# GpSimd's subtraction for the x rows' low part in four instructions, the last null-product addition in two

### What does this kernel compute?

```python
# x: (4, 128, 96, 96)
kv = jnp.einsum('oc,bchw->bohw', qkv_w, x)
kv = _dw3x3(kv, qkv_conv_w)
k, v = jnp.split(kv, 2, axis=1)
q = _ssl(x, conv5_w, conv7_w, conv9_w)      # _dwt2, four 3x3 taps, _idwt2
...
attn = jax.nn.softmax(jnp.einsum('bhdn,bhen->bhde', q, k) * temperature, axis=-1)
```

### What was edited?

`low_x` issues four GpSimd subtractions of one image each (96x384) in place of one of 96x1536, each raising the semaphore by one, and the two waits on that semaphore are scaled by four. In `null_parts` the addition of 96x512 becomes two of 96x256.

```diff
-                    sp.wait_ge(s_xl, i + 1)
+                    sp.wait_ge(s_xl, i * NIMG + NIMG)
...
                 pool.wait_ge(s_xh, i + 1)
-                nc.gpsimd.tensor_tensor(xh[1][:, slot, :, :, :].rearrange("h b c w -> h (b c w)"), xraw[:, slot, :],
-                                        xh[0][:, slot, :, :, :].rearrange("h b c w -> h (b c w)"),
-                                        ALU.subtract).then_inc(s_xl, 1)
+                for im in range(NIMG):
+                    nc.gpsimd.tensor_tensor(xh[1][:, slot, im, :, :].rearrange("h c w -> h (c w)"),
+                                            xraw[:, slot, im * GC * W:(im + 1) * GC * W],
+                                            xh[0][:, slot, im, :, :].rearrange("h c w -> h (c w)"),
+                                            ALU.subtract).then_inc(s_xl, 1)
...
-            ESTEPS = 4 + 4 + 1
+            ESTEPS = 4 + 4 + 2
...
-                nc.gpsimd.tensor_tensor(esum, esum, eprod[:, :, 1, :], ALU.add).then_inc(s_estep, 1)
-                pool.wait_ge(s_estep, base + 9)
+                for side in range(2):
+                    nc.gpsimd.tensor_tensor(esum[:, side * 2:side * 2 + 2, :], esum[:, side * 2:side * 2 + 2, :],
+                                            eprod[:, side * 2:side * 2 + 2, 1, :], ALU.add).then_inc(s_estep, 1)
+                pool.wait_ge(s_estep, base + ESTEPS)
...
-                            pe.wait_ge(s_xl, i + 1)
+                            pe.wait_ge(s_xl, i * NIMG + NIMG)
```

### Where does the old version spend its time?

The page is one execution under the profiler, slowest core; times in us unless marked ns, Lnnn a source line. Parts: engine busy times, 40 slices in busy tenths (PEclk is TensorE's granted clock), DMA queues, the critical chain, the costliest instruction groups (busy, mean ns, idle before and its releaser), DMA issues. The chain is left out here.

```text
span 1510.3 us, 35911 instructions
## 1 busy us (share of the span) xinstructions
PE 1236.3 (82%) x12644; PEld 970.2 (64%) x12644; DVE 1122.9 (74%) x1899; ACT 804.2 (53%) x1382; POOL 242.7 (16%) x241
## 2 busy tenths in 40 slices
PE   1999757889999898998989999863799999799910
PEld 0555447889888788988989988832355555455500
DVE  6777348899999999998999999905676663153384
ACT  0677654656566565665655666401224424766473
POOL 6100021122222222222222213112000000000000
PEclk9999967889899999998998989976799999899965
DMA  9966853434344343443434344035877531000069
GB/s 331 416 274 274 261 136 83 117 80 122 84 122 123 88 130 84 121 128 79 129 89 120 98 108 109 34 131 196 288 266 255 177 102 61 0 0 1 0 239 402
DMA packets 148701, 221.22 MB, mean 146 GB/s; under 512 B 115625, under 2 KB 116789, under 8 KB 144193
## 3 DMA queue, kind: packets, MB, share of 16 engines
q1 hardware_dynamic: 137456, 152.26, 32.9%
q0 software_dynamic: 6480, 47.19, 8.3%
q10 hardware_dynamic: 4608, 19.67, 3.8%
HBM read 131.84 MB, written 87.20 MB: 145 GB/s over the span
## 5 line engine op out<-in xcount | busy, mean ns | idle before, releaser
L879 DVE SCALAR_TENSOR_TENSOR b_value_sum<-b_vin,b_vtaps,b_value_sum 128x576 f32<-128x576 f32 x384 | 309.6, 806 | 0.1
L1602 PE MATMUL b_conv_bank<-b_sign,wsign 128*128 (+1 forms) x1728 | 296.7, 329 | 10.3 <-ACT b_sign L1382 7.7
L835 ACT CAST b_feat<-b_bank 96x400 f16<-96x400 f32 x255 | 124.9, 490 | 266.9 <-PE b_bank L923 266.9
L1602 PEld LDWEIGHTS b_conv_bank<-b_sign,wsign 128*128 128x128 bf16 x1728 | 168.6, 98 | 141.6 <-issue 29.7
L921 PE MATMUL b_bank<-b_tkh,b_kt 96*96 96x100 f16 x1536 | 234.3, 216 | 13.6 <-DVE b_feat L886 11.2
L922 PE MATMUL b_bank<-b_tkl,b_kt 96*96 96x100 f16 x1536 | 233.0, 215 | 0.0
L923 PE MATMUL b_bank<-b_tkh,b_kt 96*96 96x100 f16 x1536 | 232.9, 215 | 0.0
L921 PE MATMUL b_bank<-b_yh,b_tmh 96*96 96x200 f16 x768 | 209.3, 273 | 25.6 <-DVE b_yl L886 12.0
L921 PEld LDWEIGHTS b_bank<-b_tkh,b_kt 96*96 96x96 f16 x1536 | 201.6, 131 | 18.8 <-DVE b_feat L886 15.5
L923 PE MATMUL b_bank<-b_yh,b_tml 96*96 96x200 f16 x768 | 206.8, 269 | 0.0
L922 PE MATMUL b_bank<-b_yl,b_tmh 96*96 96x200 f16 x768 | 206.4, 269 | 0.0
(11 more groups left out here) (211 smaller groups left out, 2440.9 us busy)
## 6 DMA issues: line engine op xcount, KB each, us to landing
b_vin<-value_projection_scratch SPq DMA_DIRECT2D x32, 686.0 KB, 5.5
value_projection_scratch<-b_vout ACTq DMA_DIRECT2D x24, 784.0 KB, 4.6
keys_scratch<-b_khl SPq DMA_DIRECT2D x24, 784.0 KB, 3.5
b_kt<-keys_scratch SPq DMA_DIRECT2D x128, 147.0 KB, 2.8
b_xraw<-in_x SPq DMA_DIRECT2D x128, 144.0 KB, 4.8
values_scratch<-b_vacc SPq DMA_DIRECT2D x32, 576.0 KB, 3.2
b_values<-values_scratch SPq DMA_DIRECT2D x48, 384.0 KB, 3.9
out<-xs SPq DMA_DIRECT2D x25, 576.0 KB, 6.8
```

The lines of the kernel that those rows point to most:

```text
L835: nc.scalar.copy(*target(n, 0, k)).then_inc(s_hi, 1)
L879: nc.vector.scalar_tensor_tensor(whole if t == 8 else part, src, vtaps[:, t:t + 1], whole if t == 1 else part, ALU.mult, ALU.add).then_inc ...
L1602: ins = nc.tensor.matmul(cbank[k % NBK][:, 0:CH].rearrange("p (r c) -> p r c", c=W), p["wsign"][nth // NIMG][:, t * C:(t + 1) * C], padded ...
```

### How long did it take before?

| | value |
|---|---|
| time, median of 3 | 1505.48 us |
| span of the profiled execution | 1510.3 us |
| PE busy | 1236.3 us (82%) |
| VectorE (DVE) busy | 1122.9 us (74%) |
| ScalarE (ACT) busy | 804.2 us (53%) |
| GpSimd (POOL) busy | 242.7 us (16%) |
| `low_x`, line 677, on GpSimd | 32 instructions, 107.2 us, mean 3350 ns |
| the Gram stage's loop | about 210 to 980 us of the span |
| in 210 to 980 us: PE, DVE, POOL busy | 699.96, 727.73, 173.64 us of 770 |

### Did it help?

Run time went down by 3.2%.

The changed kernel takes 1462.99 us (median of 4 runs, 1461.42 to 1465.27), the kernel before 1507.82 us with the runs made beside it (1502.87 to 1511.73). The ratio of the two kernels is 0.9682, with a 95% interval of 0.965 to 0.9714: 3.2% faster. The medians differ by 44.8 us, and the ratio applied to 1507.82 us gives 47.9. Applied to the 1505.48 us that the forecast started from, it gives 1457.6 us.

The account below looks back on a forecast made before the run. The prediction took VectorE to set the pace in the Gram stage, with first taps held by GpSimd's subtraction. From 1505 us it took 21 us for shorter holds and 5 us for clock, giving 1479 us, range 1460 to 1495.

Parts of the forecast that it names:

- VectorE sets the pace, and the subtraction costs only through the held tap.: Gram stage: VectorE busy 21.11 of 21.74 us; nobody waits for GpSimd's subtraction, but first taps lose about 32 us.
- The whole tap is held to the end of the GpSimd instruction in progress.: First taps in the Gram stage: VectorE waits out GpSimd's subtraction, about 1.9 us per hold, in some 16 of 32 groups.
- A piece lasts 0.78 us and the tap waits for the second, 0.6 us in place of 1.9; 21 us come back.: First taps in the Gram stage: waiting only until 1.56 us gives back 1.3 us in each of 16 groups, 21 us.
- The clock gives back a third of 14 us, 5 us.: Held groups' granted clock: recovery worth up to 14 us over 8 heads, of which a third, 5 us, was counted.
- one low stretch of 5.40 us at 0.68 in each head of four groups: Held group of 26.95 us against 21.74: clock averaging 0.68 for 5.40 us, costing 1.7 us once in each of 8 heads.
- The null products' split moves nothing.: Null products' addition, cut in two: expected to change the time by nothing.
- Back-to-back pieces might keep the tap out of all four.: Strongest way to a slower kernel: 16 holds longer by 0.4 us, about 1512 us; slower by over 0.5% had chance 0.03.
- The sum of 26 us: Whole kernel: the forecast gain, 21 us from shorter holds and 5 us from the clock, taken off 1505 us.

### Why the prediction missed the size

The main cause of the measured outcome: before the change, VectorE's first tap of a half (a tap is one addition for the value projection, eight to a half, and the first is the only one with both of its large inputs in SBUF) stood still until GpSimd's 3.10 us subtraction was over, wherever that subtraction was recorded 0.72 to 1.04 us ahead of it. That was so in 16 of the 32 groups; these holds come to 31.4 us, on the engine that sets the pace. With the subtraction left whole and only started behind that tap, the kernel took 1462.72 us against 1515.46, the whole gain. With four pieces the holds are 0.8 us in all.

- *VectorE sets the pace, and the subtraction costs only through the held tap.* Right. A subtraction cut to a sixteenth gained no more (1467.41 us) than four pieces did (1466.71 us), and a later whole one no less (1462.72 us). Where the granted clock was full in both kernels, a group with a hold of 1.99 us took 25.25 us before and 23.26 after.
- *The whole tap is held to the end of the GpSimd instruction in progress.* Right for an instruction well under way: with the subtraction cut in two pieces instead of four, the tap came 1.0 us into a piece of 1.64 us and was held 0.46 us.
- *A piece lasts 0.78 us and the tap waits for the second, 0.6 us in place of 1.9; 21 us come back.* This is the step that failed. A piece took 0.914 us, so its end fell 0.09 us before the tap's start, and the tap went ahead of the second piece, which is recorded 0.12 us before it; GpSimd's piece was held instead, 1.704 us. It went so in all 15 such meetings. The hold was gone, not cut to a third, and the term measured 30.6 us (31.4 - 0.8) where 21 was forecast. The kernel before already showed that a GpSimd instruction recorded just ahead need not hold the tap: in 8 groups its whole subtraction is recorded 0.19 to 0.31 us ahead, the tap takes 0.81 us, and the subtraction 3.96 to 4.08. Pieces of 0.78 us would have put the second one 0.22 us ahead of the tap, in that same range, so the size of a piece alone may not account for the miss; what lets the tap go first stays open.
- *The clock gives back a third of 14 us, 5 us.* Too small as well. The stage of the change (the Gram stage) shrank by 43.6 us, of which the holds are 30.6; the other 13 us go with the granted clock, 0.91 before and 0.96 after over the stage, though no run varied the clock by itself. I had counted one low stretch of 5.40 us at 0.68 in each head of four groups. It was one of the mild ones: another held group had 6.50 us at 0.50, 0.75 over its 27.31 us, and the groups of 222 to 358 us averaged 0.82. Nor did it go with the hold. The forecast compared that group (26.95 us, clock 0.94) with a neighbour at another place in its head (21.74 us); the same group without a hold, in the kernel after, still took 25.72 us at 0.93.
- *The null products' split moves nothing.* Right: with the low part in four pieces and that addition (of sums that GpSimd forms once in four groups) left whole, the kernel took 0.9686 of the time before, with it 0.9682.
- *Back-to-back pieces might keep the tap out of all four.* They didn't. In the two traces with four pieces one first tap of 128 was held, by 0.7 us, and it met other GpSimd instructions.

One of the 8 meetings of the kernel before in which the tap went first, from the timelines of GpSimd and of VectorE:

```profile
474.70 3.98 POOL L677 TENSOR_TENSOR b_xl<-b_xraw,b_xh 96x1536 f16<-96x1536 f32 x1 [15.36 <-ACT b_xh L800]
```

```profile
474.91 0.81 DVE L879 SCALAR_TENSOR_TENSOR b_value_sum<-b_vin,b_vtaps,b_vacc 128x576 f32<-128x576 f32 x1
```

The group that took 26.95 us before, as a window of the kernel after (length; busy and count of PE, PEld, DVE, ACT, POOL; granted clock; DMA):

```profile
474.80:500.52 25.72, 20.73 (x300) 19.44 (x298) 22.18 (x37) 14.39 (x28) 5.22 (x6) 0.93 0.39 107
```

The sum of 26 us against 45 to 48 us was off by these two terms. That the tap is held by the subtraction was as told; who goes first when the two start close together was not. Outside the Gram stage the span differs by 5.5 us, which isn't the change's: in the six traces that remainder, of the same code, lies between 725.0 and 730.7 us.

The Trainium skill, page "SBUF — State Buffer", section "SBUF: two separate sides", says that VectorE and GpSimd contend for a shared port pair, that of VectorE's instructions those in a 2-port mode and those with two SBUF inputs take part, the latter only against a GpSimd instruction that reads SBUF, and that "whichever [...] starts first gets the pair for the whole instruction; the other fully blocks". The traces agree on who takes part: first taps were held up to 2.2 us, while the 384 taps whose sum lies in PSUM took 799 to 821 ns, during the subtraction too. On the order the recorded starts agree with it where they are about 0.5 us or more apart; within 0.3 us either went first, as told further below.

### What carries over to other kernels?

When one instruction's mean is far above that of the same shape with another home for one input (1304 against 806 ns), look at what runs beside it, and count the excess times the number. Here cutting the other engine's instruction and starting it later were equal cures (1466.71 and 1462.72 us, with intervals that overlap), as nobody waited for it. With cut pieces the gain hangs on where the piece's end falls against the start of the instruction that was held, so both are to be worked out with the instruction's fixed part (0.91 us for a quarter of 3.10 us), and where two recorded starts are within 0.3 us of each other, either may go first. A stall on the pace-setting engine cost its own length at full clock; over the stage 43.6 us came back for 30.6 us of holds, and the rest lay in groups whose granted clock had been lower. To say what a stall costs, compare a group with the one at the same place in its head, not with its neighbour.

### What did the runs show of the hardware?

- The recorded start doesn't tell who is held when two starts are close. A tap at 475.80 us went ahead of a GpSimd piece whose record starts at 475.68, and the kernel before has one that went ahead of a subtraction recorded 0.31 us earlier. With the subtraction whole and started later, a tap recorded at 424.45 us, 0.24 us behind a GpSimd instruction of 0.46 us, took 1.27 us: it was held for 0.46 us, until 424.91, and a second GpSimd instruction had started at 424.63 meanwhile. What decides isn't shown.
- GpSimd's subtraction has a fixed part: 0.36, 0.91, 1.64 and 3.10 us for 96, 384, 768 and 1536 columns, that is 1.9 us per 1000 columns and 0.18 us. By an estimate that gives a held tap its usual 0.81 us once it runs, a held tap resumed about 0.18 us before the record of the GpSimd instruction ended (499.54 us against 500.17 - 0.81 = 499.36 us).
- A hold works both ways: where the tap got in first, GpSimd's subtraction took 3.98 us for 3.10 before, and its second piece 1.70 us for 0.91 after.
- TensorE's granted clock showed two levels only, 0.50 and 1.00, and each of the five kernels with the holds gone or short spent less of the stage at the lower one, 52 to 76 us against 138.
